# The order of two products and their signals in a gated feed-forward, one transformer layer

**Profiler page.** How to read it: one execution, slowest core, us unless ns; L and a number is a source line. 1 busy time by engine, 2 the same in 40 slices (tenths; PEclk the granted TensorE clock), 3 DMA queues, 4 the chain that set the end, 5 groups by cost and what they waited for, 6 DMA issues and landing times.

```text
span 505.3 us, 7637 instructions
## 1 busy us (share of the span) xinstructions
PE 491.4 (97%) x2220; PEld 382.4 (76%) x2220; DVE 419.7 (83%) x1228; ACT 412.7 (82%) x730; POOL 143.2 (28%) x160
## 2 busy tenths in 40 slices
PE   7899999999999999999999999999999999999994
PEld 6567666766766678888888888888888888888893
DVE  6789999999977579769789797797897987976966
ACT  4878678678656698989989889899898898998973
POOL 5354274374373102001231222212312312121121
PEclk9899999999999999999999999999999999999997
DMA  5840000000000000120220211302302112022012
GB/s 169 277 133 1 2 0 2 1 2 1 2 0 1 1 2 21 41 65 21 84 90 34 83 55 60 93 21 83 103 22 83 63 62 83 30 74 63 21 42 65
DMA packets 37354, 25.95 MB, mean 51 GB/s; under 512 B 1825, under 2 KB 32466, under 8 KB 37330
## 3 DMA queue, kind: packets, MB, share of 16 engines
q1 hardware_dynamic: 37330, 25.66, 16.1%
HBM read 14.36 MB, written 11.27 MB: 51 GB/s over the span
## 4 chain that ended last, share of the span: by engine, by line
PE 89%; DVE 4%; ACT 3%; issue 1%; POOL 1%; DMA 1%; POOLq 0%; DVEq 0%; ACTq 0%
PE ps_h L1534 44%; PE ps_yt L1326 12%; PE ps_y L1534 5%; PE ps_u L1534 5%; PE ps_g L1534 4%; PE ps_max L1283 3%; PE ps_s L1308 3%; PE ps_s L1310 3%; PE ps_prep L1258 3%; PE ps_prep L1339 2%; PE ps_prep L1253 1%; PE ps_t L1534 1%; PE ps_max L1339 1%; DVE h_full L1006 1%; DMA x_sb<-x_dram 1%
## 5 line engine op out<-in xcount | busy, mean ns | idle before, releaser
L1534 PE MATMUL ps_h<-h_hi,w_hi 128*128 128x512 f32 (+1 forms) x520 | 198.3, 384 | 0.0
L1534 PE MATMUL ps_h<-h_lo,w_hi 128*128 128x512 f32 (+1 forms) x520 | 197.9, 383 | 0.0
L1534 PEld LDWEIGHTS ps_h<-h_hi,w_hi 128*128 128x128 f32 x520 | 97.7, 188 | 19.5
L1534 PEld LDWEIGHTS ps_h<-h_lo,w_hi 128*128 128x128 f32 x520 | 97.8, 188 | 19.3
L455 POOL TENSOR_TENSOR ln_rstd<-ln_var,minus_half 128x8 f32<-128x8 f32 (+2 forms) x20 | 28.2, 1409 | 179.8 <-DVE ln_var L282 179.8
L1326 PE MATMUL ps_yt<-probs,xa 128*128 128x512 f32 (+1 forms) x192 | 76.0, 500 | 0.0
L1006 DVE SCALAR_TENSOR_TENSOR h_full<-ps_u,scales,gate 128x512 f32<-128x512 f32 x64 | 46.4, 746 | 34.9 <-ACT gate L679 34.9
L553 ACT ACTIVATE probs<-ps_s 128x512 f32<-128x512 f32 (+1 forms) x96 | 45.2, 492 | 22.6 <-PE ps_s L1310 22.0
L690 ACT ACTIVATE h_full<-ps_h,scales 128x512 f32<-128x512 f32 x64 | 44.2, 690 | 22.1 <-PE ps_h L1534 11.0
L1017 DVE TENSOR_TENSOR h_lo<-h_full,h_hi 128x512 fp32r<-128x512 f32 x64 | 46.1, 737 | 16.8 <-ACT h_hi L695 16.7
L504 POOL TENSOR_TENSOR x_sb<-x_sb,y_ln 128x512 f32 (+1 forms) x13 | 33.6, 2586 | 79.9 <-DVE y_ln L1036 79.9
(11 more groups left out here) (146 smaller groups left out, 937.5 us busy)
## 6 DMA issues: line engine op xcount, KB each, us to landing
out_dram<-x_sb SPq DMA_DIRECT2D x15, 256.0 KB, 2.3
x_sb<-x_dram SPq DMA_DIRECT2D x7, 512.0 KB, 3.7
y_rows<-y_blocks SPq DMA_DIRECT2D x14, 256.0 KB, 2.0
y_tok<-y_rows SPq DMA_DIRECT2D x14, 256.0 KB, 2.8
x_rows<-x_blocks SPq DMA_DIRECT2D x13, 256.0 KB, 2.0
xt_raw<-x_rows SPq DMA_DIRECT2D x13, 256.0 KB, 3.1
w_raw<-w_mlp_t_dram SPq DMA_DIRECT2D x1, 2816.0 KB, 12.4
x_sb<-x_dram SPq DMA_DIRECT2D x2, 256.0 KB, 3.0
```

What stands on the lines that cost most here:

```text
L1534: ins = pe.matmul(bank, w[:, chunk, cols], h[:, k, :], start=(k == 0 and n == 0), stop=(k == len(weights) - 1 and n == len(passes) - 1))
```

**Old kernel.**

| what | value |
|---|---|
| median time | 505.8 us |
| the profiled execution's own time | 507.06 us |
| its span | 505.3 us |
| TensorE matmul busy | 491.4 us (97%) |
| VectorE busy | 419.7 us (83%) |
| ScalarE busy | 412.7 us (82%) |
| TensorE's share of the chain that ended last | 89% |
| mean granted TensorE clock | 0.991 |
| one weight load (`ps_h`) | 188 ns |

**Task.**

```python
# x: (8, 1024, 128) float32
x = x + layernorm(attention(layernorm(x)))     # causal, values split in heads
x = x + layernorm(ffn(layernorm(x)))

def ffn(x):                                    # weights are ternary
    h = silu(x @ w1.T * w1_s) * (x @ w2.T * w2_s)     # 128 -> 512
    h = gelu(h @ h1.T * h1_s)                         # 512 -> 512
    h = gelu(h @ h2.T * h2_s)                         # 512 -> 512
    return h @ w3.T * w3_s                            # 512 -> 128
```

**Modification.** In the steps of the third and later groups, the product with W2 (second factor) of a chunk is issued ahead of the product with W1 (gate), and the W2 product increments no semaphore. VectorE there waits only for the activated gate. The wait of TensorE for the gating two chunks back stands ahead of both products of chunks 2 and 3 in every group. The first two groups keep the old order and both signals.

```diff
-            def gate_h1(g, c):
+            def gate_h1(g, c, u_last):
                 v.wait_ge(gate_ready, KC * g + c + 1)
-                v.wait_ge(u_done, KC * g + c + 1)
+                if u_last:
+                    v.wait_ge(u_done, KC * g + c + 1)
...
-                gate_h1(g, 0)
-                gate_h1(g, 1)
+                gate_h1(g, 0, first or second)
+                gate_h1(g, 1, first or second)
...
             def up(g, c, general, three):
                 if c == 0:
                     pe.wait_ge(xt2_ready, g + 1)
-                if c == 3 or c == 2 and not three:
+                if c >= 2:
                     pe.wait_ge(gated, KC * g + c - 1)
+                if three:
+                    product(ps_u[:, c % 2, :], [(W2, columns(c))], xt_hi, xt_lo, general)
                 product(g_bank(c, three), [(W1, columns(c))], xt_hi, xt_lo, general).then_inc(g_done, 1)
-                if c == 2 and three:
-                    pe.wait_ge(gated, KC * g + 1)
-                product(ps_u[:, c % 2, :], [(W2, columns(c))], xt_hi, xt_lo, general).then_inc(u_done, 1)
+                if not three:
+                    product(ps_u[:, c % 2, :], [(W2, columns(c))], xt_hi, xt_lo, general).then_inc(u_done, 1)
```

More of the change, by code:

```diff
@@ L1064, in mlp_step @@
                 lo_h1(g, 0)
-                gate_h1(g, 2)
+                gate_h1(g, 2, first or second)
                 lo_h1(g, 1)
-                gate_h1(g, 3)
+                gate_h1(g, 3, first or second)
                 if not has_3:
```

**Forecast.** The prediction took TensorE to bound the kernel from the third group on. 14 groups times 0.5 us gave 7.0 us, so 505.8 + 7.0 = 512.8 us, range 508.2 to 515.5.

**Outcome.** New time over old: 1.0114, so slower.

The changed kernel takes 511.33 us (median of five runs, 511.16 to 512.48) against 505.80 us; the ratio is 1.0114, 95% interval 1.0092 to 1.0137. It is slower by 5.5 us.

A forecast was written before the change was run, and what follows sets the result against it.

The forecast's parts named there:

- The two causes that it named: Third group on, chunk 2: TensorE's stall of about 0.25 us for the first gating, and ScalarE's activation 0.7 us later.
- TensorE bounds the stretch from the third group on: Third group on: matmuls follow each other at about 0.23 us without a gap, 64 products in 14.53 us; new waits count fully.
- TensorE stalls by 0.25 us for the first gating: Chunk 2's second factor overwrites the bank the first gating reads; with weights loaded ahead (188 ns), TensorE stalls about 0.25 us.
- The Silu of chunk 2 comes 0.7 us late: ScalarE's activation of chunk 2's gate moves from 388.52 to about 389.23 us, behind two matmuls (0.47 us) and the stall.
- The slack ahead of the third layer's third chunk is 0.25 us: First Gelu must end before that chunk rewrites its bank; slack 0.25 us, so TensorE has waited about 0.5 us by then.
- The Gelu of the third chunk may add 0.1 us a group: Third chunk's Gelu: a possible further 0.1 us a group, beside the 14 groups times 0.5 us.
- Four signals fewer a group give back 0.3 us: Dropped signals: four fewer a group may give back some 0.3 us in all.
- The other side: TensorE's sequencer hides the shift, only cheaper signalling shows: 1.5 us, about 504.3 us; chance of within 0.5%: 0.10.
- The later gate signals of chunks 0 and 1 cost nothing: Chunks 0 and 1: later gate signals cost nothing, as the table load began before its Gelu's input was complete.
- the first two stalls: Waits for the first gating and ahead of the third layer's third chunk: about 0.5 us a group together.
- a last term that the sum left out: The Gelu of the third chunk: may add 0.1 us a group.

**Why the prediction was right.**

The change was forecast to cost 7.0 us, 512.8 us in all; it took 511.33 us, slower by 5.5 us (ratio 1.0114, 1.0092 to 1.0137). The two causes that it named were both there. Their sizes were not, and that the sum came out near is in part luck.

**Main cause.** From the third group on TensorE has no pause to give, and the change delays the gate's product of chunk 2 behind the second factor's. The Silu of chunk 2 starts 0.61 us later against TensorE's work: 2.97 us after the down projection's start (391.86 - 388.89) where it was 2.36 us (388.52 - 386.16). ScalarE carries that down its queue to the Gelus whose banks the `ps_h` products overwrite, and the 64 products of the third and the second layer of a group take 14.83 us in place of 14.53. The smaller part is TensorE's own wait, since the second factor's product overwrites the bank that the first gating reads: a pair of 0.63 us in place of 0.47. Together a group takes 20.56 us in place of 20.11, and there are 14 such groups (6.3 us; the medians are 5.5 us apart). With chunk 2's second factor given a free bank, the first wait went and the late Silu stayed: 20.39 us a group, 509.40 us. With only the wait moved ahead in the old order, the late Silu went and the wait stayed: 20.20 to 20.24 us, 506.88 us. With the order and signals of chunks 2 and 3 put back the time was that of before, 506.18 us against 506.07 us.

**TensorE bounds the stretch from the third group on, so any new wait of it counts in full.** This held. The kernel before has groups of 20.11 us without a wait, and the 0.45 us that the pairs lost is what the group lost.

**TensorE stalls by 0.25 us for the first gating.** The mechanism was right, the size too large: the pair lost 0.16 us. The forecast put the 188 ns of the weight load between the gating's end and the matmul. The load did wait until 390.62 us, but the matmul is recorded as starting at the same time and lasting 0.50 us, where an ordinary one lasts 0.40. Part of the load was hidden.

**The Silu of chunk 2 comes 0.7 us late.** It came 0.61 us late; the difference is the smaller stall.

**The slack ahead of the third layer's third chunk is 0.25 us, so TensorE has lost 0.5 us by then.** Slack is how late ScalarE may come before TensorE loses time. This is the term that was mis-sized most. By the third chunk TensorE had lost 0.16 + 0.14 = 0.30 us, so with a lateness of 0.61 us the slack was 0.31 us. The forecast read it from the end of the Gelu to the estimated start of the weight load, which adds the same 188 ns to the cost that the records show hidden in part.

**The Gelu of the third chunk may add 0.1 us a group.** It adds 0.15 us: that is what is left of the 0.45 us. The forecast named this term and left it out of its sum: 0.1 us in 14 groups is 1.4 us, and with it and the 0.3 us for signals the sum would be 513.9 us and not 512.8. Here, at the start of the second layer, ScalarE is latest against TensorE, and this point sets the total. When the scaling of the down projection was moved behind the first Gelu, the wait in the third layer vanished and the group still took 20.56 us. So the sum is not a list of stalls but the lateness less the smallest slack. That slack is 0.15 us, since 0.61 us of lateness cost 0.45 us. It can also be estimated from the kernel before. There 0.34 us lie between this Gelu's end and the matmul behind it. A matmul due just as its bank comes free loses 0.16 us, as the first stall shows: the gating ended at 390.56 us and the matmul was due at 390.57. That leaves 0.18 us. With the bank free, where the Silu starts 2.81 us after the down projection and is 0.45 us late, the rule gives 0.45 - 0.15 = 0.30 us, and 0.28 us was measured. It holds where it gives more than TensorE's own first wait: with only the wait moved ahead the Silu was 0.12 us late (2.48 us after the down projection's start), and TensorE still lost the 0.09 to 0.13 us of that wait. When the scaling was cut from 512 columns to 8 (0.27 us in place of 0.69) ScalarE made up the rest of the lateness and the 64 products were back at 14.51 us.

**Four signals fewer a group give back 0.3 us.** No row showed this price, and they give back nothing that shows: with the signals of the second factor put back, the pair still takes 0.47 us and the group 20.57 us. The Trainium skill, "TensorE: Matmul & The Clock Gate", section "The cost: per-tile semaphore tail", gives 26.3 ns to each increment where many small matmuls run side by side and each increments. Carried over to matmuls in sequence, 56 increments fewer would be an estimated 1.5 us; the traces don't agree with that for these 128x512 matmuls.

**The other side: both waits are just met, and cheaper signalling gives 504.3 us.** Neither held. The 42 new waits are on record. The price was the difference between a pair of products with a signal (0.467 us) and two of the 64 (0.454 us), taken for all eight pairs of a group, though only four lose a signal; and a pair without a signal takes 0.47 us too. What makes that difference is open.

**The later gate signals of chunks 0 and 1 cost nothing.** This held. With the new order in these two chunks alone a group took 20.11 us. The forecast's reason is right for the third layer's Gelu: its table load began at 390.91 us, and the last matmul of its input ran from 391.32 us for 0.39 us. The Silu's own table load shows the same in the changed kernel: it runs from 387.80 us for 1.28 us, and the last matmul of the Silu's input, 0.47 us later than before, ends at 387.96 us, inside it.

The total came out well because the first two stalls, 0.5 us where 0.30 us was lost, stood beside a last term that the sum left out and that measured 0.15 us.

**What to carry to other kernels.**

Before two products are swapped, look at who reads each result: here one feeds an engine that runs without pause for the next few microseconds, the other only a multiplication that waits for that engine anyway. The first belongs in front, even where a signal could be saved. Where one lateness meets several bank waits, the cost here was the lateness less the smallest slack on the way, not the sum of what each wait would cost alone. Taking one of two such waits away only moved its 0.14 us to the next.

**What the runs showed of the hardware.**

- Four more increments a group on 128x512 matmuls cost nothing that shows: 0.47 us a pair with it or without, and 286.1 us from the first to the last down projection both ways, with 52 increments more in one of them.
- After a wait at the weight load, the matmul behind it is recorded with the same start as its load (390.62 us), lasts 0.50 us in place of 0.40, and the next follows 0.34 us later in place of 0.23. The load was held from 390.30 to 390.62 us, and the pair lost 0.16 us.
- ScalarE's table load does not wait for the data of the activation behind it: it starts at 394.24 us, and the last matmul of the Gelu's input ends at 394.59. It leaves almost no gap: the activation before it ends at 394.22 us, it runs for 1.28 us, and the Gelu starts at 395.53. The Trainium skill, "ScalarE: Activation LUTs", section "What ACT_TABLE_LOAD costs", gives 1283 ns for the load, with which the trace agrees, and about 1380 ns more for a drain, of which this trace shows nothing.
